# Gates of a mixture-of-experts MLP broadcast from DRAM by DMA instead of by a matmul and a copy

**Trace summary.** One profiled execution on the slowest core, in us unless ns is written; L12 is line 12 of the kernel. 1 busy time (PEld: TensorE's weight loads), 2 busy tenths in 40 slices (PEclk: granted clock), 3 DMA queues, 4 the chain that ended last, 5 costly groups with the idle time before them and its releaser, 6 DMA issues. The chain is left out here.

```text
span 550.1 us, 5021 instructions
## 1 busy us (share of the span) xinstructions
PE 504.1 (92%) x1418; PEld 258.8 (47%) x1418; DVE 399.4 (73%) x512; ACT 294.8 (54%) x476; POOL 296.7 (54%) x271
## 2 busy tenths in 40 slices
PE   5969999559999999998999999998998999999995
PEld 2323444144444444443433443345555655688883
DVE  3459787788988789995976698698797974343442
ACT  3596777253337544433346353445788953455542
POOL 0135565475856466761756285684575783245541
PEclk9777999959999999997999999898999999999999
DMA  7900000221313324130233322132435300000001
GB/s 209 364 22 1 2 0 20 95 95 48 106 57 114 122 73 138 53 120 19 71 80 104 95 88 105 56 96 58 108 96 141 117 1 1 19 20 0 1 1 38
DMA packets 25755, 40.61 MB, mean 74 GB/s; under 512 B 4392, under 2 KB 10200, under 8 KB 25728
## 3 DMA queue, kind: packets, MB, share of 16 engines
q1 hardware_dynamic: 25728, 40.30, 24.0%
HBM read 39.04 MB, written 1.25 MB: 73 GB/s over the span
## 5 line engine op out<-in xcount | busy, mean ns | idle before, releaser
L922 POOL TENSOR_TENSOR hC<-hs,Cs 128x512 f32<-128x512 f32 x128 | 184.2, 1456 | 76.9 <-DVE hs L1064 47.5
L1064 DVE TENSOR_TENSOR_SCAN hs<-dA,dBu 128x512 f32<-128x512 f32 x128 | 151.4, 1213 | 20.1 <-ACT dA L759 14.7
L541 PE MATMUL Y<-hC,id_sb 128*128 128x512 f32 x256 | 122.4, 605 | 2.2 <-POOL hC L922 2.0
L759 ACT ACTIVATE dA<-delta,nA 128x510 f32<-128x510 f32 x128 | 86.5, 686 | 67.3 <-DVE hs L1064 66.9
L621 PE MATMUL PB<-early,w_sb 128*128 128x512 f32 (+1 forms) x208 | 101.2, 632 | 3.1 <-DVE xT L1108 1.3
L625 PE MATMUL PB<-xT,wr 128*128 128x512 f32 x384 | 99.2, 407 | 4.1 <-ACT thf L861 2.9
L625 PEld LDWEIGHTS PB<-xT,wr 128*128 128x128 f32 x384 | 72.2, 190 | 26.6 <-issue 6.8
L666 PE MATMUL DN<-act_t,w_sb 128*128 128x512 f32 (+1 forms) x168 | 78.6, 596 | 0.1
L541 PEld LDWEIGHTS Y<-hC,id_sb 128*128 128x128 f32 x256 | 46.9, 191 | 61.9 <-issue 51.4
L954 POOL TENSOR_TENSOR act_t<-thf,cbs 128x512 f32<-128x512 f32 (+1 forms) x26 | 35.5, 1364 | 65.1 <-ACT cbs L869 60.1
L1057 DVE TENSOR_TENSOR dBu<-du,Bs 128x1024 f32<-128x1024 f32 x48 | 70.2, 1462 | 0.1
(11 more groups left out here) (132 smaller groups left out, 524.4 us busy)
## 6 DMA issues: line engine op xcount, KB each, us to landing
Bs<-rows SPq DMA_DIRECT2D x48, 256.0 KB, 3.6
Cs<-rows SPq DMA_DIRECT2D x48, 256.0 KB, 3.3
w_sb<-in_w1T SPq DMA_DIRECT2D x1, 1584.0 KB, 11.6
w_sb<-in_w3T SPq DMA_DIRECT2D x1, 1584.0 KB, 15.0
w_sb<-in_w2T SPq DMA_DIRECT2D x1, 1536.0 KB, 18.3
x_sb<-in_x SPq DMA_DIRECT2D x1, 1024.0 KB, 8.1
pk<-in_pkG SPq DMA_DIRECT2D x4, 256.0 KB, 2.8
qs<-in_scG SPq DMA_DIRECT2D x32, 32.0 KB, 2.0
```

What stands on the lines that cost most here:

```text
L541: nc.tensor.matmul(Y[j][:, :], id_sb[:, :], hC[:, j, s % RC, :], start=False, stop=(n == DS - 1)).then_inc(y_done[j], 1)
L759: nc.scalar.activation(dA[j][:, :].rearrange("p (b l) -> p b l", b=HB)[:, :, 1:L], delta[:, ph % 2, j, :].rearrange("p (b l) -> p b l", b= ...
L922: nc.gpsimd.tensor_tensor(hC[:, j, s % RC, :], hs[:, s % RH, j, :], Cs[:, s % RBC, :], ALU.mult).then_inc(hc_ready, 1)
L1064: nc.vector.tensor_tensor_scan(hs[:, s % RH, j, :], dA[j][:, :], dBu[:, s % RU, j, :], 0.0, ALU.mult, ALU.add).then_inc(h_ready, 1)
```

**Old kernel.**

| what | value |
| --- | --- |
| median of 3 runs | 553.77 us (552.37 to 554.07) |
| the profiled execution | 551.88 us, span 550.1 us |
| TensorE matmuls (PE) | busy 504.1 us (92%) |
| VectorE (DVE) | busy 399.4 us (73%) |
| GpSimd (POOL) | busy 296.7 us (54%) |
| ScalarE (ACT) | busy 294.8 us (54%) |
| DMA, queue 1 | 40.30 MB, 24.0% of 16 engines |

**Reference program.**

```python
h = x + tanh(g0) * mamba0(ctx, layernorm(x))              # selective scan, 16 states
# first MLP, mixture of 8 experts (F = 176, top 2) and a shared one; t = token
xl = layernorm(h)
shared = silu(xl @ ws1.T) * (xl @ ws3.T) @ ws2.T
scores = sigmoid(xl @ gate_w.T)
_, topk = top_k(scores + bias, 2)
sel = take_along_axis(scores, topk, 1)
c = zeros((T, 8)).at[arange(T)[:, None], topk].add(sel / sel.sum(1, keepdims=True))   # the gates
act = silu(einsum('th,efh->etf', xl, we1)) * einsum('th,efh->etf', xl, we3)
routed = einsum('etf,ehf,te->th', act, we2, c)
h = h + tanh(g1) * (shared + routed)
h = h + tanh(g2) * mamba1(ctx, layernorm(h))              # second selective scan
# second MLP: weights in 4-bit codes with scales, gelu(gate) * up, down; F = 2048
h = h + tanh(g3) * ffn4(layernorm(h))
```

**Modification.** The matmul and the copy of every gate tile are gone, with the owner matrix, its load and its copy. The gates, transposed to 8 rows of 512 tokens in plain 32-bit, are copied to SBUF, written to DRAM once in each pass, and each of the 11 expert tiles is filled by one or two broadcasting transfers into a ring of three buffers, three tiles ahead. They go through SyncE's queue, which also carries the B and C rows of the scans. The shared expert's tiles have no product with a gate: VectorE writes their second product straight to `act_t`. The order list is laid anew all through; its core around the first gates is shown.

```diff
+GT = E * FE // P
+RG = 3
...
+def experts_of(g):
+
+    lo = g % GT * P
+    return [(e, max(e * FE, lo) - lo, min((e + 1) * FE, lo + P) - lo)
+            for e in range(lo // FE, (lo + P - 1) // FE + 1)]
+
+
+def gate_fills(g):
+
+    return sum(len(experts_of(q)) for q in range(g % RG, g + 1, RG))
...
-up1.0 tanh1.0 mul1.0 x1.4 s18.1 cb1.0 s19.0 s19.1 z1.0 z1.1
-up1.1 tanh1.1 mul1.1 cb1.1
-up1.2 tanh1.2 s20.0 down1.0 s20.1 s21.0 s21.1 mul1.2 cb1.2 s22.0 down1.1
-up1.3 s22.1 s23.0 tanh1.3 down1.2 s23.1 mul1.3 cb1.3
...
+up1.0 tanh1.0 mul1.0 x1.4 s18.1 cb1.0
+up1.1 tanh1.1 s19.0 down1.0 s19.1 z1.0 mul1.1 z1.1 cb1.1
+up1.2 tanh1.2 s20.0 s20.1 mul1.2 cb1.2
+up1.3 s21.0 tanh1.3 s21.1 s22.0 s22.1 z1.2 down1.1 down1.2 s23.0 s23.1 mul1.3 cb1.3
+up1.4 tanh1.4 unpack0 s24.0 s24.1 p2.0 mul1.4 cb1.4 s25.0 s25.1
...
+up2.0 tanh2.0 mul2.0 x2.4 down1.12 cb2.0 post1.0 s38.0 s38.1 post1.1
+up2.1 tanh2.1 mul2.1 cb2.1 s39.0 s39.1
+up2.2 tanh2.2 s40.0 down2.0 down2.1 mul2.2 cb2.2 deq2
+up2.3 tanh2.3 down2.2 s40.1 s41.0 unpack4 mul2.3 cb2.3 z2.0 z2.1
...
-        elif what == "cb":
-            keys.append((first_tile(at[0]) + at[1], "gate"))
...
-        c2 = sb("c2", [P, NT, SELK])
-        cT = sb("cT", [SELK, 2, HT], F32R)
+        c2 = sb("c2", [P, NT, E])
+        cT = sb("cT", [E, HT])
...
-        cbs = sb("cbs", [P, HT])
+        cbs = sb("cbs", [P, RG, HT])
...
-            sp.dma_start(owner_f, owner).then_inc(ld_m, 16)
...
+            def write_gates(k):
+
+                sp.wait_ge(cT_ready, k)
+                sp.dma_start(rows[0, (k - 1) * E:k * E, :], cT[:, :]).then_inc(gates_written, 16)
+
+            def load_gates(g):
+
+                sp.wait_ge(gates_written, 16 * (g // GT + 1))
+                if g >= RG:
+                    sp.wait_ge(act0_ready, first_tile((g - RG) // GT + 1) + (g - RG) % GT + 1)
+                for e, a, b in experts_of(g):
+                    row = g // GT * E + e
+                    sp.dma_start(cbs[a:b, g % RG, :], rows[0, row:row + 1, :].broadcast_to([b - a, HT])).then_inc(g_filled[g % RG], 16)
...
+                elif what == "pre" and at[1] == 4:
+                    write_gates(at[0])
+                    for t in range(RG):
+                        load_gates((at[0] - 1) * GT + t)
+                elif what == "cb" and at[1] + RG < GT:
+                    load_gates((at[0] - 1) * GT + at[1] + RG)
...
-                        mm = nc.tensor.transpose(cP[0:SELK, q * P:(q + 1) * P], c2[:, q, :], id_sb[:, :])
+                        mm = nc.tensor.transpose(cP[0:E, q * P:(q + 1) * P], c2[:, q, :], id_sb[:, :])
...
-                    h1, h3 = (s1_done, fi + 1), (s2_done, fi + 1)
+                    h1, h3 = (s1_done, fi + 1), (s2_done, (k - 1) * GT + t + 1) if t < GT else (act0_ready, fi + 1)
...
-            def cb(k, t):
-                fi = first_tile(k) + t
-                rows = rows_of(k, t)
-                if t == 0:
-                    pe.wait_ge(cT_ready, k)
-                nc.tensor.matmul(passing((fi, "gate"), cbs_ready, fi + 1)[0:rows, :], owner_r[:, t * P:t * P + rows],
-                                 cT[:, k % 2, :], start=True, stop=True).then_inc(cb_ready, 1)
...
-                    nc.scalar.activation(cT[:, k % 2, :], PB[bank_of[k, "c"]][0:SELK, :], ACT.Copy).then_inc(chi_ready, 1)
+                    if k > 1:
+                        act.wait_ge(gates_written, 16 * (k - 1))
+                    nc.scalar.activation(cT[:, :], PB[bank_of[k, "c"]][0:E, :], ACT.Copy).then_inc(cT_ready, 1)
...
-            def cb(k, t):
-                fi = first_tile(k) + t
-                rows = rows_of(k, t)
-                act.wait_ge(cb_ready, fi + 1)
-                if fi:
-                    act.wait_ge(act0_ready, fi)
-                nc.scalar.activation(cbs[0:rows, :], PB[bank_of[fi, "gate"]][0:rows, :], ACT.Copy).then_inc(cbs_ready, 1)
...
             def cb(k, t):
                 fi = first_tile(k) + t
-                r = rows_of(k, t)
-                pool.wait_ge(cbs_ready, fi + 1)
-                pool.wait_ge(s2_done, fi + 1)
+                g = (k - 1) * GT + t
+                pool.wait_ge(g_filled[g % RG], 16 * gate_fills(g))
+                pool.wait_ge(s2_done, g + 1)
                 if fi >= 2:
                     pool.wait_ge(dn_done, fi - 1)
                 if fi == 0:
                     pool.wait_ge(xin_ready, 2 * PH)
-                nc.gpsimd.tensor_tensor(act_t[0:r, fi % 2, :], thf[0:r, :], cbs[0:r, :], ALU.mult).then_inc(act0_ready, 1)
+                nc.gpsimd.tensor_tensor(act_t[:, fi % 2, :], thf[:, :], cbs[:, g % RG, :], ALU.mult).then_inc(act0_ready, 1)
...
-            nc.vector.memset(c2[:, :, :], 0.0).then_inc(dve_chain, 1)
-            links[0] += 1
-            dve.wait_ge(dve_chain, 1)
-            nc.vector.memset(c2[:, :, E:E + 1], 1.0)
...
-            def routing():
-
-                dve.wait_ge(ld_m, N_M)
-                nc.vector.tensor_copy(owner_r[:, :], owner_f)
...
-                elif st == 4:
-                    dve.wait_ge(chi_ready, k)
-                    low = cT[32:SELK, k % 2, :]
-                    nc.vector.tensor_tensor(low, PB[bank_of[k, "c"]][32:SELK, :], low.bitcast(F32), ALU.subtract).then_inc(cT_ready, 1)
...
-                nc.vector.tensor_tensor(c2[:, :, 0:E], sc[:, :, :], per, ALU.mult)
-                nc.vector.tensor_tensor(c2[:, :, 32:32 + E], sc[:, :, :], per, ALU.mult).then_inc(c_ready, 1)
+                nc.vector.tensor_tensor(c2[:, :, :], sc[:, :, :], per, ALU.mult).then_inc(c_ready, 1)
...
-                    nc.vector.tensor_tensor(thf[0:r, :], thf[0:r, :], up3[0:r, :], ALU.mult).then_inc(s2_done, 1)
+                    if t < GT:
+                        nc.vector.tensor_tensor(thf[:, :], thf[:, :], up3[:, :], ALU.mult).then_inc(s2_done, 1)
+                    else:
+                        dve.wait_ge(dn_done, fi - 1)
+                        nc.vector.tensor_tensor(act_t[0:r, fi % 2, :], thf[0:r, :], up3[0:r, :], ALU.mult).then_inc(act0_ready, 1)
```

More of the change, by code:

```diff
@@ L146 @@
-up3.0 down2.12 deq8 tanh3.0 mul3.0 post2.0 post2.1 split28
-up3.1 tanh3.1 unpack5 s54.1 down3.0 mul3.1 deq5 split29
[L148 to L153, removed]
-up3.8 tanh3.8 down3.7 unpack7 s59.0 mul3.8 deq7 split36
@@ L155 @@
[L155 to L159, removed]
+i0.0 i0.1 c0.0 c0.1 i1.0 i1.1 z0.0 p0.0 p0.1 z0.1 z0.2 c1.0 c1.1 p0.2 z0.3 lead0 p1.0 s0.0 s0.1 s1.0 p1.1 s1.1
+   s2.0 p1.2 s2.1 s3.0 s3.1 s4.0 s4.1 i2.0 s5.0 s5.1 c2.0 s6.0 s6.1 i2.1 s7.0 s7.1 c2.1 s8.0 s8.1 i3.0 s9.0 s9.1
+   c3.0 i3.1 s10.0 s10.1 s11.0 s11.1 c3.1 s12.0 s12.1 s13.0 s13.1 s14.0 s14.1 s15.0 s15.1 gate0.0 gate0.1
+   gate0.2 gate0.3 lead1 s16.0 x1.0 s16.1 x1.1 s17.0 s17.1 x1.2 s18.0 x1.3
@@ new lines @@
+up1.0 tanh1.0 mul1.0 x1.4 s18.1 cb1.0
[3 more added lines that the diff above has]
+up1.4 tanh1.4 unpack0 s24.0 s24.1 p2.0 mul1.4 cb1.4 s25.0 s25.1
+up1.5 tanh1.5 s26.0 s26.1 mul1.5 p2.1 down1.3 down1.4 deq0 cb1.5
+up1.6 s27.0 tanh1.6 s27.1 mul1.6 cb1.6
+up1.7 tanh1.7 z1.3 down1.5 s28.0 s28.1 mul1.7 cb1.7 p2.2 s29.0
+up1.8 tanh1.8 s29.1 s30.0 down1.6 down1.7 unpack1 mul1.8 deq1 cb1.8
@@ new lines @@
+up1.9 s30.1 s31.0 s31.1 down1.8 tanh1.9 lead2 mul1.9 cb1.9
+up1.10 tanh1.10 gate1.0 s32.0 down1.9 s32.1 s33.0 mul1.10 cb1.10 gate1.1 s33.1 gate1.2
+up1.11 gate1.3 tanh1.11 mul1.11 down1.10 x2.0 s34.0 s34.1 s35.0 s35.1 down1.11 x2.1
+up1.12 tanh1.12 s36.0 s36.1 s37.0 x2.2 mul1.12 unpack2 s37.1 x2.3
+up2.0 tanh2.0 mul2.0 x2.4 down1.12 cb2.0 post1.0 s38.0 s38.1 post1.1
+up2.1 tanh2.1 mul2.1 cb2.1 s39.0 s39.1
+up2.2 tanh2.2 s40.0 down2.0 down2.1 mul2.2 cb2.2 deq2
+up2.3 tanh2.3 down2.2 s40.1 s41.0 unpack4 mul2.3 cb2.3 z2.0 z2.1
@@ new lines @@
+up2.4 tanh2.4 mul2.4 p3.0 cb2.4 z2.2 down2.3 deq4
+up2.5 tanh2.5 s41.1 s42.0 mul2.5 cb2.5 p3.1 s42.1
+up2.6 tanh2.6 s43.0 mul2.6 unpack3 down2.4 down2.5 deq3 cb2.6
+up2.7 tanh2.7 s43.1 p3.2 down2.6 z2.3 mul2.7 cb2.7
+up2.8 s44.0 s44.1 down2.7 s45.0 tanh2.8 s45.1 mul2.8 cb2.8 s46.0 s46.1 s47.0 s47.1
+up2.9 tanh2.9 lead3 gate2.0 mul2.9 cb2.9
+up2.10 s48.0 gate2.1 tanh2.10 down2.8 s48.1 mul2.10 down2.9 s49.0 s49.1 gate2.2 cb2.10
+up2.11 tanh2.11 gate2.3 mul2.11 x3.0 s50.0 s50.1 x3.1 split26 down2.10
@@ new lines @@
+up2.12 tanh2.12 s51.0 s51.1 s52.0 mul2.12 unpack8 split27
+up3.0 s52.1 s53.0 s53.1 s54.0 down2.11 down2.12 deq8 tanh3.0 mul3.0 post2.0 post2.1 split28
+up3.1 tanh3.1 unpack5 s54.1 down3.0 mul3.1 deq5 split29
+up3.2 tanh3.2 s55.0 s55.1 down3.1 down3.2 unpack9 mul3.2 split30
+up3.3 tanh3.3 deq9 mul3.3 split31
+up3.4 tanh3.4 s56.0 mul3.4 split32 down3.3
+up3.5 s56.1 tanh3.5 z3.0 unpack6 z3.1 z3.2 mul3.5 down3.4 deq6 down3.5 split33
+up3.6 tanh3.6 s57.0 unpack10 s57.1 s58.0 mul3.6 split34
+up3.7 down3.6 deq10 tanh3.7 mul3.7 split35 z3.3 s58.1
@@ L160 @@
+up3.8 tanh3.8 down3.7 unpack7 s59.0 mul3.8 deq7 split36
+up3.9 tanh3.9 s59.1 s60.0 s60.1 mul3.9 down3.8 split37
+up3.10 tanh3.10 unpack11 down3.9 s61.0 mul3.10 deq11 split38
+up3.11 tanh3.11 down3.10 s61.1 down3.11 mul3.11 s62.0 s62.1 s63.0 s63.1 split39
```

(49 more changed lines are left out.)

**After the run.** The kernel now needs 4.5% less time.

The changed kernel took 528.02 us (median of 4 executions, 527.28 to 529.87), and the kernel before 553.07 us beside it. The ratio is 0.9554, with a 95% interval of 0.9519 to 0.9589: 25 us faster. The forecast of 543.3 us lies 15 us above it, and the lower end of the range, 537 us, 9 us.

A forecast was written before the change was run, and what follows sets the result against it. TensorE was taken as the limit from the first MLP's start to the end of the scans. 553.8 us less 14.2 us of gate matmuls plus 3.7 us of stall gave 543.3 us, range 537 to 550 us.

The forecast's parts named there:

- the order: Whole kernel: the forecast's sum has no term for the relaid order list.
- the gates' terms: Gate path on TensorE: 14.2 us taken off and 3.7 us of stall added, the only terms in the sum.
- The gate matmuls: TensorE's stream: 26 matmuls gone, 12.2 and 0.9 us, plus 1.1 us of waiting, 14.2 us off the end one for one.
- The stall on the way through memory: TensorE waiting for the first gated tile: 2.7 us in the first half and 1 us in the second.
- The estimate of the way: Gates through memory: copy 0.6, write 2.0, broadcast 3.6, GpSimd 1.4 us, so 7.6 us to the first gated tile.
- the loads three tiles ahead: Later expert tiles' gate transfers: loaded three ahead, they should not be waited for.
- The shared expert's tiles: Shared expert's tiles: no term of their own, only their matmuls among the 26 taken off TensorE.
- ScalarE's copies: ScalarE: loses 15.5 us of copies and 40.6 us of waiting for the gate matmuls, off the critical path.
- The way to slower: SyncE's queue: gate loads waiting for GpSimd delay B and C rows, two microseconds at eight or so scan steps, giving 559 us; chance of slower 0.08.

The follow-up runs named there:

- the first four experiments: Kernel before with new order list, 544.92 us; changed kernel with old order, 539.99 us, with 26 gate matmuls back, 537.11 us, with those and their copies, 552.84 us.

**Why the prediction was wrong about the size of the gain.**

The forecast was 543.3 us, 537 to 550 us. It took 528.02 us, so the direction was right and the size was not: 25 us gained for 10.5 us forecast.

**The main cause.** The gain has two parts, and the forecast had one of them. The new order list alone, in the kernel before, brought 553.4 to 544.9 us. The rest of the change alone, in the old order, brought it to 540.0 us, which lies inside the forecast's range. Both together gave 528.0 us. By the medians that is 8.5 + 13.4 us and 3.5 us more; by the ratios (1.8% and 2.5% of a whole of 4.5%) the two parts nearly add up, so it is not shown that they help each other. In the new order the 16.9 us of the rest split in two. Taking only the shared expert's tiles off the gate path brought 544.9 to 537.4 us (7.5 us, 6.3 us by the ratios), and moving the 22 expert tiles' gates to transfers brought the last 9.4 us (8.4 us by the ratios).

**The step that failed: the order was counted as nothing.** The sum held only the gates' terms and never asked what the relaid list would do; it was worth 8.5 us in the kernel before and 12.0 us in the changed one (10.0 and 10.6 us by the ratios). What it did can be estimated by splitting each execution's span into span times mean granted clock (its length at full speed) and the rest (what the slow clock cost). The rest is an upper bound, since a slow clock costs nothing where TensorE waits. The means over the 13 executions of the kernel before beside the first four experiments, and over four of each other kernel:

| kernel | at full speed | lost to the clock, at most |
| --- | --- | --- |
| before | 525.9 us | 26.2 us |
| before, new order list | 522.7 us | 20.1 us |
| changed, old order list | 512.7 us | 26.0 us |
| changed | 507.2 us | 19.2 us |

The new order takes 6 to 7 us off the right column in either kernel, and the rest of the change takes nothing off it in the old order. The order also takes 3.2 us off the left column without the rest of the change and 5.5 us with it. TensorE's busy time, which holds no waits, agrees: with the new order list alone its 1418 matmul records took 498.3 us where they took 504.1 us, and it was not busy for 42.8 us where that was 46.0 us.

```profile
PE 498.3 (92%) x1418; PEld 257.5 (48%) x1418; DVE 405.2 (75%) x512; ACT 294.9 (55%) x476; POOL 295.7 (55%) x271
```

Most of the order's gain lies in one region. From the second to the fourth `x_sb` sum (the output of the second scan phase to that of the third, with most of the second MLP pass) it took 122.79 to 116.05 us in the kernel before and, with the rest of the change in, 115.74 to 109.29 us, and the granted clock there rose from 0.97 to 1.00 both times. A smaller part lies at the start. The granted clock in the first 52 us, first in the kernel before, then with the new order list alone:

```profile
0.00:52.00 52.00, 38.67 (x66) 14.50 (x66) 29.07 (x43) 33.42 (x49) 12.96 (x17) 0.80 0.50 157
```

```profile
0.00:52.00 52.00, 39.15 (x71) 15.20 (x72) 30.91 (x45) 35.11 (x52) 13.64 (x19) 0.87 0.51 157
```

Some of this is chance: two other kernels with the old list there were granted 0.84 in their profiled executions, and all six with the new list 0.87. The clock has two levels, 1.2 and 2.4 GHz, and in the kernel before one stretch at 1.2 GHz lies where TensorE had waited 1.18 us at the first output transposes: the clock was 0.66 from 250 to 260 us, and eight `up` matmuls took 5.63 us that take 3.60 us in the changed kernel. The Trainium skill, "TensorE: Matmul & The Clock Gate", section "What's actually happening", says that the throttled state is the default and that activity releases it; the slow matmuls behind that wait agree with it. But filling that one wait by moving one scan step left the time at 553.8 against 555.3 us (ratio 0.9982, 0.9960 to 1.0003), though the clock there rose from 0.83 to 0.91. In its place another stretch was slow: behind a wait of 0.78 us that both kernels have, eight `up` matmuls took 5.40 us where they had taken 3.70 us. So that one wait is not the order's gain; which steps of the new list bring it, and how much of the clock's share follows from filled waits, stays open.

**The gate matmuls, counted one for one at 14.2 us: right in kind, too large.** With 26 matmuls of the same shape, whose results nobody reads, put back the changed kernel took 537.1 us, 9.1 us more (7.4 us by the ratios), while those matmuls were busy for 12.7 us. TensorE's idle time fell by 3.3 us meanwhile: some of its work lies in waits even where it is busy 97% of the time.

**The stall on the way through memory, counted at 3.7 us: it hardly came.** The forecast had TensorE wait 2.7 us in the first half and 1 us in the second for the first gated tile. The estimate of the way was good (7.6 us, and 7.4 us from the copy to the end of the first product). What was mis-sized is the work that TensorE has meanwhile, counted at about 5 us. One `up` tile is eight matmuls in the record and takes 3.60 us, not four of 635 ns, and the state sums take another 3.4 us (124.65 to 128.08 us), so 7 us in all. TensorE waited 0.62 us at the first use and not at all for the first gated tile of the second half. GpSimd waited for the gates' transfers only at those two tiles (2.5 and 11.0 us), and the loads three tiles ahead were in time, as forecast. "Issue the DMA early, do compute, wait on its semaphore late" is how the Trainium skill puts it ("DMA: Bandwidth & Descriptors", "Rules for kernel authors"); the trace agrees, as 0.62 of 7.4 us are left to see.

**The shared expert's tiles: missed.** They were counted only as matmuls. Their two tiles end each pass, so GpSimd's product, the copy and the gate matmul lay in the chain to `down`, the output transposes and the next step. Dropping them in the new order gave 7.5 us (6.3 us by the ratios), of which four matmuls at the price above are 1.4 us (9.1 / 26 x 4). TensorE's wait before the second pass's output transposes fell from 3.5 to 0.9 us, and the stage that holds it by 2.7 us; where the rest of the gain lies is not traced. In the old order their share was not measured.

With the old order list kept, the change took 540.0 us, close to the forecast's 543.3 us, but partly by luck: the matmuls were worth less than counted, the stall was nearly absent, and the shared expert's tiles brought what nobody had counted.

**ScalarE's copies, counted as nothing because they are off the critical path: right.** With 26 matmuls and 26 copies put back, each matmul with a turn of its own in the rotation of the PSUM banks, the changed kernel took 538.7 us against 537.1 us with the matmuls alone, and the intervals overlap.

**The way to slower, SyncE held up: it did not happen.** The forecast's slower case was 16 us of waits for B and C rows, held up behind gate loads in SyncE's order. SyncE did wait for GpSimd before gate loads (12 times, 38.6 us in all), but VectorE waited only 2.6 us in all for B rows, twice.

**What to carry to other kernels.**

When a diff also relays the order of steps, price it as a change of its own: where TensorE is busy 92% of the span, 8% are still waits and the clock was below full for part of the rest. Here the order of steps won 8.5 to 12.0 us there, beside 13.4 to 16.9 us for the work that was removed. Tiles that end a pass can be worth more than their share of the busy time, since whatever they pass through stands in the chain to the next step: here 7.5 us for four of 26 tiles. A PSUM bank that must be copied out should not be the one that the next matmul takes: the same 26 copies cost about 1.5 us with the banks in rotation and 15.7 us without.

**What the hardware showed that was not expected.**

- With the same work, the order of steps changed what the slow clock can have cost from 26.2 to 20.1 us in the mean, and this held over all executions of the two kernels beside each other (granted clock 0.943 to 0.956 before, 0.958 to 0.965 with the new order list alone). Single executions of the kernel before at another time reached 0.958.
- The same wait does not always bring the same clock: behind a wait of 0.78 us at the same point of the list, eight `up` matmuls took 3.70 us in one execution and 5.40 us in another whose list differed only 40 us earlier.
- Broadcasts of 256 KB from DRAM for the gates in a mixed queue landed in 3.5 us (median of eight), as fast as the B rows of the scans did in the kernel before (3.6 us), with 5.4 MB more moved and the DMA share of the stage that shrank most at 0.45 and not 0.29. The C rows became slower, from 3.3 to 4.1 us, and GpSimd, which reads them, is not seen waiting for them.
